# Decoder layer on one core: the second half's tokens normalised one slot ahead of their transposes

### What does this kernel compute?

```python
def _layernorm(x, axis=-1, eps=1e-05):
    m = jnp.mean(x, axis=axis, keepdims=True)
    v = jnp.var(x, axis=axis, keepdims=True)
    return (x - m) / jnp.sqrt(v + eps)
...
    def proj(w):
        y = jnp.einsum('btc,dc->btd', x, w)
        return y.reshape(B, T, n_head, h).transpose(0, 2, 1, 3)
    q, k, v = (proj(wq), proj(wk), proj(wv))
    q = _apply_rope(q, sin, cos)
    k = _apply_rope(k, sin, cos)
...
x = x + _L0_attn_ref(_layernorm(x, axis=-1), L0_attn_wq, L0_attn_wk, L0_attn_wv, L0_attn_wo)
```

### Which lines change?

`norm_in` moves by one slot: loads and `norm` of the second half's blocks run in the last six slots of step 5 and the first two of step 6. A new function `rows_in` gives, for these blocks, the block of the slot before, and `rows_t`, `xhi` and `xlo` follow it, so they keep their slots. The first two loads are issued in slot 0 of step 5 instead of slot 1. On VectorE `xlo` now uses the block of `rows_in`, `norm` that of `norm_in`. Besides, the semaphores of the rope table and of the causal table become one (`tables_in`), so that a wait for the causal table waits for 32. The first half keeps its order.

```diff
@@ -144,15 +144,15 @@
     STEPS = 2 * NJ
     SLOTS = [(J, t) for J in range(STEPS) for t in range(HT)]
     KINDS = [4, 5, 0, 1, 2, 3] + [0, 1, 2, 3, 4, 5]
-    HALF_AT = 3
+    NORM_AT = 2
     SCALE = (-1.0 / D ** 0.5, 1.0)
     FEED_AT = len(SLOTS) - HT
     k = Kit(nc, "a", LOW_AT)
     ident = feed.ident
-    (x_in0, x_in1, var_ready, rstd_ready, xn_ready, xt_ready, xhi_ready, xlo_ready, chain_s, const_in, rope_in,
+    (x_in0, x_in1, var_ready, rstd_ready, xn_ready, xt_ready, xhi_ready, xlo_ready, chain_s, const_in,
      w_in0, w_in1, w_in2, w_in3, whi_ready, wlo_ready, mm_done, ab_ready, roped, shi_ready, slo_ready,
      st_out0, st_out1, v_ready, v_out0, v_out1) = semaphores(
-        nc, keep, "a", "x_in0 x_in1 var_ready rstd_ready xn_ready xt_ready xhi_ready xlo_ready chain const_in rope_in "
+        nc, keep, "a", "x_in0 x_in1 var_ready rstd_ready xn_ready xt_ready xhi_ready xlo_ready chain const_in "
         "w_in0 w_in1 w_in2 w_in3 whi_ready wlo_ready mm_done ab_ready roped shi_ready slo_ready "
         "st_out0 st_out1 v_ready v_out0 v_out1")
     x_in, st_out, v_out, w_in = [x_in0, x_in1], [st_out0, st_out1], [v_out0, v_out1], [w_in0, w_in1, w_in2, w_in3]
@@ -178,11 +178,15 @@
 
         if J == 0 and t + 2 < HT:
             return t + 2
-        if J == NJ - 1 and t >= HALF_AT:
-            return HT + t - HALF_AT
-        if J == NJ and t < HALF_AT:
-            return NT - HALF_AT + t
+        if J == NJ - 1 and t >= NORM_AT:
+            return HT + t - NORM_AT
+        if J == NJ and t < NORM_AT:
+            return NT - NORM_AT + t
         return None
+
+    def rows_in(J, t):
+
+        return norm_in(J, t) if J == 0 or J * HT + t == 0 else norm_in(*SLOTS[J * HT + t - 1])
 
     def half_stored(sp):
         for s in range(2):
@@ -267,21 +271,21 @@
             if u is not None and u < HT:
                 load_x(u)
 
-            if J == NJ - 1 and t == 1:
+            if J == NJ - 1 and t == 0:
                 load_x(HT)
                 load_x(HT + 1)
             if u is not None and HT < u < NT - 1:
                 load_x(u + 1)
             if n == 0:
                 load_w(1)
-                sp.dma_start(rope_sb[:, :, :], rope).then_inc(rope_in, 16)
+                sp.dma_start(rope_sb[:, :, :], rope).then_inc(feed.tables_in, 16)
             if t == 5 and J + 2 < STEPS:
                 load_w(J + 2)
             if n >= 3:
                 store(*SLOTS[n - 3])
             if n == FEED_AT:
                 half_stored(sp)
-                sp.dma_start(feed.causal[:, :], causal_d).then_inc(feed.causal_in, 16)
+                sp.dma_start(feed.causal[:, :], causal_d).then_inc(feed.tables_in, 16)
                 load_heads(sp, feed, 0, feed.Q0, feed.K0, qk_hi, qk_lo)
                 load_values(sp, feed, 0, feed.V0, v_dram)
         for n in (-3, -2, -1):
@@ -338,7 +342,7 @@
         xhi(1)
         split_w(0, range(2, PARTS))
         for J, t in SLOTS:
-            u = norm_in(J, t)
+            u = rows_in(J, t)
             if u is not None:
                 xhi(u)
             for r in behind(J, t) or ():
@@ -409,7 +413,7 @@
         split_w(0, range(2, PARTS))
         for n, (J, t) in enumerate(SLOTS):
             if rope_tile(J, t) == 0:
-                dve.wait_ge(rope_in, 16)
+                dve.wait_ge(feed.tables_in, 16)
             u = norm_in(J, t)
             if u is not None:
                 norm(u)
@@ -844,7 +849,7 @@
                 maxima(it, n, s)
                 behind(it, n, s)
 
-        dve.wait_ge(feed.causal_in, 16)
+        dve.wait_ge(feed.tables_in, 32)
         every(dve, body, last_it)
         for n in range(NB):
             behind(ITS, n, ITS % 2)
```

More of the change, by code:

```diff
@@ L112, in __init__ @@
         self.expo = Kit(nc, "feed", EXPO_AT).sb("expo", [P, 1])
-        (self.causal_in, self.b_in0, self.b_in1, self.bv_in0, self.bv_in1, self.piece_in0,
+        (self.tables_in, self.b_in0, self.b_in1, self.bv_in0, self.bv_in1, self.piece_in0,
          self.piece_in1, self.out_hi, self.out_lo, self.c_in0, self.c_in1, self.bq_in0, self.bq_in1, self.twice,
          self.a_in0, self.a_in1, self.a_hi, self.a_lo, self.expo_ready) = semaphores(
-            nc, keep, "feed", "causal_in b_in0 b_in1 bv_in0 bv_in1 piece_in0 piece_in1 out_hi out_lo c_in0 c_in1 "
+            nc, keep, "feed", "tables_in b_in0 b_in1 bv_in0 bv_in1 piece_in0 piece_in1 out_hi out_lo c_in0 c_in1 "
             "bq_in0 bq_in1 twice a_in0 a_in1 a_hi a_lo expo_ready")
```

### Where does the old version spend its time?

How to read it: one execution, slowest core, us unless ns; L and a number is a source line. 1 busy time by engine, 2 the same in 40 slices (tenths; PEclk the granted TensorE clock), 3 DMA queues, 4 the chain that set the end, 5 groups by cost and what they waited for, 6 DMA issues and landing times. The chain is left out here.

```text
span 2990.5 us, 56003 instructions
## 1 busy us (share of the span) xinstructions
PE 2907.4 (97%) x20218; PEld 2191.3 (73%) x20218; DVE 2295.0 (77%) x5227; ACT 2125.7 (71%) x4002; POOL 566.9 (19%) x575
## 2 busy tenths in 40 slices
PE   7999999999989999999999999999999999999998
PEld 6888788766666887777777777777777777777765
DVE  5355644399989456888889888889888888888756
ACT  2122221299999124999999999999999999999865
POOL 0022221133221001112121212112121212112022
PEclk9999999999999999999999999999999999999999
DMA  5335343477776796113121213212131212212141
GB/s 173 112 121 183 127 151 120 113 188 194 185 179 150 214 287 173 36 36 71 36 71 36 71 37 86 53 36 71 36 71 36 71 36 52 55 36 60 39 135 78
DMA packets 255600, 300.42 MB, mean 100 GB/s; under 512 B 16160, under 2 KB 167904, under 8 KB 255072
## 3 DMA queue, kind: packets, MB, share of 16 engines
q1 hardware_dynamic: 255328, 296.85, 36.4%
HBM read 204.52 MB, written 92.27 MB: 99 GB/s over the span
## 5 line engine op out<-in xcount | busy, mean ns | idle before, releaser
L1292 PE MATMUL d_T<-feed_ident,d_prob 128*128 128x128 f32 x6144 | 838.3, 273 | 1.4 <-ACT d_PT L1396 0.8
L1385 ACT ACTIVATE d_prob<-d_prob,dsmall_nmax 128x1608 f32<-128x1608 f32 x512 | 836.3, 1633 | 0.7 <-DVE dsmall_nmax L1452 0.7
L1292 PEld LDWEIGHTS d_T<-feed_ident,d_prob 128*128 128x128 f32 x6144 | 732.8, 141 | 57.2 <-issue 11.9
L1396 ACT ACTIVATE d_PT<-d_T 128x512 f32<-128x512 f32 x1024 | 596.6, 595 | 148.8 <-PE d_T L1292 147.9
L1452 DVE CUSTOM_DVE_ANT_0 d_prob<-d_SC,cross_mask 128x804 f32<-128x804 f32 x512 | 508.6, 993 | 173.4 <-PE d_SC L1275 173.4
L1452 DVE CUSTOM_DVE_ANT_0 d_prob<-d_SC,cross_mask,dsmall_nmax 128x804 f32<-128x804 f32 x512 | 535.7, 1046 | 0.1
L1314 PE MATMUL ffn_O<-d_PT,near_V 128*32 128x512 f32 x3072 | 408.7, 604 | 0.0
L765 ACT ACTIVATE b_prob<-b_prob,b_nmax 128x128 f32<-128x128 f32 (+3 forms) x512 | 284.2, 562 | 101.5 <-DVE b_nmax L810 98.9
L1463 DVE COPY d_PT<-d_T 128x512 f32<-128x512 f32 x512 | 351.2, 686 | 4.7 <-PE d_T L1292 4.7
L1275 PE MATMUL d_SC<-cross_K,feed_Q 128*128 128x402 f32 x1024 | 320.4, 394 | 4.2 <-DVE dsmall_nmax L1452 3.8
L1275 PE MATMUL d_SC<-cross_K,qs_Q 128*128 128x402 f32 x1024 | 319.5, 393 | 0.0
(11 more groups left out here) (204 smaller groups left out, 4411.6 us busy)
## 6 DMA issues: line engine op xcount, KB each, us to landing
cross_kraw<-in_ctxT SPq DMA_DIRECT2D x128, 201.0 KB, 3.7
a_wraw<-in_wqkvT SPq DMA_DIRECT2D x48, 512.0 KB, 6.9
qk_hi<-a_st_hi SPq DMA_DIRECT2D x64, 256.0 KB, 2.4
qk_lo<-a_st_lo SPq DMA_DIRECT2D x64, 256.0 KB, 2.6
a_x<-in_x SPq DMA_DIRECT2D x16, 512.0 KB, 4.4
v_dram<-a_vst SPq DMA_DIRECT2D x32, 256.0 KB, 2.3
feed_K<-qk_hi SPq DMA_DIRECT2D x32, 256.0 KB, 6.9
feed_K<-qk_lo SPq DMA_DIRECT2D x32, 256.0 KB, 7.2
```

What stands on the lines that cost most here:

```text
L1292: last = nc.tensor.transpose(T[:, b, c * P:(c + 1) * P], prob[:, n % RING, (4 * g + c) * P:(4 * g + c + 1) * P], ident[:, :])
L1385: nc.scalar.activation(prob[:, n % RING, :], prob[:, n % RING, :], ACT.Exp, bias=nmax[:, s, 1, n:n + 1], scale=-1.0, accum_out=rsum[:, s, ...
L1396: nc.scalar.activation(PT[:, qt % 2, 4 * g:4 * g + 4, j * P:(j + 1) * P], T[:, slot_of(use), :].rearrange("p (c t) -> p c t", t=P), ACT.Co ...
```

### How long did it take before?

| what | value |
|---|---|
| median of three runs | 2990.29 us |
| the profiled execution's own time | 2992.28 us |
| its span | 2990.5 us |
| TensorE (PE) busy, whole span | 2907.4 us, 97% |
| VectorE (DVE) busy | 2295.0 us, 77% |
| ScalarE (ACT) busy | 2125.7 us, 71% |
| GpSimd (POOL) busy | 566.9 us, 19% |
| busy in 200 to 300 us: PE, DVE | 98.22, 59.82 us |
| busy in 300 to 380 us: PE, DVE | 73.58, 48.51 us |
| granted clock in 300 to 380 us | 0.98 of full speed |

### What was predicted before the run?

The prediction took TensorE to bound the projections, with waits for VectorE's normalised blocks. Removing 9.7 us and adding 1.6 us of new waits nets 8 us: 2990.3 - 8 = 2982.5 us, range 2979.5 to 2987.5.

### What happened to the run time?

New time over old: 0.9975, so close to no change.

| | before | changed |
|---|---|---|
| median, 14 runs each | 2988.93 us | 2981.49 us |
| lowest to highest | 2982.79 to 2996.04 | 2977.34 to 2987.25 |
| ratio | | 0.9975, 95% interval 0.9966 to 0.9984 |
| span of the profiled execution | 2990.5 us | 2981.8 us |
| from the first to the last transposes of the second half | 55.80 us | 47.26 us |

The kernel is 7.4 us faster by the medians; its interval runs from 4.8 to 10.2 us. No work went: VectorE is busy for as long as before.

What follows compares the result with a forecast made beforehand.

Steps and rivals of the forecast that it cites:

- the five waits for the normalised block: TensorE's waits at the second half's token-block transposes: 8.1 us in all, once 4.8 us; all should go.
- the gain would reach the end of the kernel: TensorE is the bound until the projections end, so the net 8 us should reach the kernel's end.
- The term for the old waits: Second half's transposes: 8.1 us of waits for the normalised block and 1.6 us of clock, 9.7 us in all, should go.
- The term for the new waits: Transposes behind the weight split: TensorE waits for VectorE's low part of the block before, 0.3 + 1.2, say 1.6 us.
- 6.6 us a slot: TensorE's slot time behind the weight split: it wants the low part after 12.2 us, done after about 12.5.
- The clock: Stretch behind the 4.8 us wait: granted clock 0.57, partly 1.2 GHz instead of 2.4, costing another 1.6 us.
- The way to the other side: VectorE paces all eight transposing slots, waits pass 1 us, clock falls; some 12 us of waits, 2993 us; slower: chance 0.02.

### Why was the prediction right in its mechanism, and which terms were mis-sized?

**The main cause of the outcome.** VectorE runs in program order, and in the kernel before the normalisation of a token block stood in the very slot at whose end TensorE transposes it, once behind a weight split of 4.9 us. TensorE waited. With every normalisation a slot ahead, the seven slots from the first to the last transposes of the second half take 47.26 us in place of 55.80, 8.5 us less; of these, 3.8 us went in the four slots ahead of the split and 4.7 us in the three behind it. The kernel took 7.4 us less (2988.93 to 2981.49 us, ratio 0.9975, interval 0.9966 to 0.9984). With the loads and semaphores put back as before and only the order of the normalisations changed, the stretch took 47.25 us, so the side parts of the change bring nothing to it.

**The prediction named the right wait, and all of it went.** It said that the five waits for the normalised block, 8.1 us with one of 4.8, would go, and that two new ones, for VectorE's low part behind the split, would come. The profile shows exactly these: the first kind is gone, the second is there twice, 1.18 and 1.28 us. With the split moved behind all normalisations as well, the two new ones went too and the stretch took 44.43 us, so that they are the split's debt, as said. It also said that the gain would reach the end of the kernel, since TensorE bounds the projections. Up to the attention stage it did: from the last of these transposes to the first row maxima of that stage all seven profiles took 246.5 to 246.6 us.

**The term for the old waits was too small.** It counted 8.1 us of waits and 1.6 us of clock, 9.7 us. Measured against slots without a wait (6.35 us each, 44.4 for seven), the old stretch lost 11.4 us. The missing 1.6 us are waits that the matmul row does not show, 0.15 to 0.27 us in each of the seven slots: a slot that was listed without any took 6.62 us, which is 0.27 more than 6.35. The ends of matmuls in the profile are modelled and overlap the next instruction, so a short idle time vanishes under them. The last slot of the kernel before shows it: no wait is listed at the matmuls, but the weight loads of the transposes have one, and they start 0.05 us after the normalised block is ready (328.29 + 0.82 = 329.11 us):

```profile
328.29 0.82 DVE L374 TENSOR_SCALAR a_xn<-a_x,a_mv,a_rstd 128x1024 f32<-128x1024 f32 x1 [0.67 <-POOL a_rstd L294]
329.16 0.86 PEld L442 LDWEIGHTS a_Tx<-feed_ident,a_xn 128*128 128x128 f32 x8 [0.46 <-DVE a_xn L374]
```

The weight-load row of the kernel before names all seven waits, but makes them too long: 11.2 us, where the loss without the 1.6 us of clock is 9.8.

```profile
PEld a_Tx L442 <- DVE a_xn L374: 11.2, 7, 5.3
PE a_Tx L442 <- DVE a_xn L374: 8.1, 5, 4.8
```

The Trainium skill, page "Perfetto Trace Analysis", section "Identifying the Most-Contended Engine", says that matmul busy time is not a good measure of how close TensorE is to its peak, because pipelined matmuls look smaller in the trace, and points to the busy share of weight loads beside the achieved arithmetic. For idle time this trace agrees in part: the weight loads show two waits that the matmuls hide, but 8.1 us by the one row and 11.2 by the other lie on both sides of the 9.8.

**The term for the new waits was too small as well.** The prediction had 0.3 + 1.2 us, called 1.6. Against 6.35 us a slot the two cost 1.34 + 1.49 = 2.8 us. The step that failed is TensorE at "6.6 us a slot": that slot held a hidden wait. The forecast set two times against each other, each counted from the end of the transposes of the block before last: when TensorE wants the low part, and when VectorE has it. At 6.35 us a slot TensorE wants the first of these low parts after 11.7 us (2 x 6.35 - 1.03), not after 12.2, and VectorE has it after 12.9 (310.80 - 297.94), not after 12.5; the transposes start another 0.14 us later. The two mis-sized terms nearly cancel: 11.37 - 2.83 = 8.54 us in the stretch, where 9.7 - 1.6, some 8 us, was forecast. That the sum fits better than either term is in part luck.

**The clock was a cost, but not one that could be had by itself.** The prediction added 1.6 us for the stretch behind the 4.84 us wait, where the granted clock was 0.57, partly at its lower level of 1.2 GHz. With TensorE given 20 throw-away matmuls in that wait, the granted clock behind it stayed at 1.00; yet the stretch shrank by 0.73 us only, because the next block's wait grew from 0.33 to 1.20 us. About half of what TensorE lost to the clock was hidden behind VectorE, which was late for the next block anyway. In the sum for the change it counts in full, since there the next normalisation is early too. The Trainium skill, page "TensorE: Matmul & The Clock Gate", section "What's actually happening", gives 1.2 and 2.4 GHz as the two levels, the lower one after idling; the stretches behind waits of 4.84 and 3.40 us, with 0.57 and 0.51, agree with it.

**What was thought after the result, and fell.** The 4.84 us wait looked like one bad place. With only the block behind the split normalised ahead of it, this wait went, but the next block's normalisation was then late by 3.40 us, and the stretch took 53.88 us in place of the 49.5 expected; the kernel was 2 us faster. VectorE has to be ahead by a slot for every block. The other remedy, the split moved behind the last of these blocks and the normalisations left where they were, took 50.25 us. The four stretches in us:

| | split in its place | split moved |
|---|---|---|
| normalised in the slot of the transposes | 55.80 | 50.25 |
| normalised a slot ahead | 47.26 | 44.43 |

The two remedies overlap, since both act on the long wait. Moving the split is worth 5.55 us by itself and 2.83 on top of the change; the order is worth 8.54 us by itself and 5.82 with the split out of the way. So the larger part of the gain does not need the split: with it out of the way, normalisations in the slot of the transposes still cost each of the seven slots between 0.27 and 1.43 us.

**The way to the other side did not open.** The prediction's strongest case against itself was that VectorE, with a normalisation ahead of each rotation, becomes the pacer in all eight slots. The profile after shows TensorE without a gap from 250 to 300 us; VectorE was busy for 41.13 of those 50 us.

**The size at the end of the kernel stays less certain than in the stretch.** At the start of the attention stage the changed kernel led by 10.4 us (its first row maxima at 565.3 us in place of 575.7), 1.8 us of it from before the first of these transposes (271.52 and 273.36 us). These 1.8 us need not be the change's: three other kernels whose code is that of the kernel before up to there began them at 271.59, 271.69 and 272.35 us. At the output projection the lead was 7.0 us (969.8 and 976.8). At the end it was 8.7. The attention stage between them, the same code in all kernels, took from 398.4 us to 407.5 us in the seven profiles. In it TensorE waits for the loads of the keys, 2.0 and 3.0 us in the profile before and 3.8 and 3.1 after. The waits for these loads are 2.4 us in the shortest of the seven stages and 7.1 in the longest, a part of the difference. What makes this stage vary was not tried. With the split moved on top of the change the kernel's median fell by another 5.9 us, over five runs, where the stretch gave 2.8; the rest is not explained.

### What carries over to other kernels?

Where an engine in program order feeds TensorE once per slot, look at what stands between its last free moment and the wanted result. Work that is wanted in a slot belongs a slot ahead, for every block and not only at the worst place; a burst such as a weight split is better put where nobody waits for this engine, and here both together left no wait. Two remedies for one wait overlap, so that what one is worth has to be measured with and without the other. Size a gap by the distance between repeated instructions against a slot that runs free: the idle time listed at the matmuls came out too small here (8.1 us for 9.8) and that at the weight loads too large (11.2). A loss of clock counts as a gain only if nothing else holds the next step.

### What was not expected of the hardware?

A wait of TensorE of 3.40 us was enough for a granted clock of 0.51 in a stretch behind it, while waits of 1.2 us left it at 1.00. A transposing slot whose matmuls are listed without a wait still lost 0.27 us of 6.62. And the attention stage differs by up to 9 us between executions of kernels that do not differ there.
